# Two DRAM tables instead of four for the adding transfers of routed expert results

### What does this kernel compute?

```python
tki = jax.lax.top_k(masked, TOPK)[1]                       # TOPK = 8 of E = 32
...
combine = (jax.nn.one_hot(tki, E, dtype=tkw.dtype) * tkw[..., None]).sum(1)
g = jax.nn.silu(jnp.einsum('th,eih->tei', h, w_gate))
u = jnp.einsum('th,eih->tei', h, w_up)
routed = jnp.einsum('tei,ehi->th', g * u * combine[:, :, None], w_down)
sg = jax.nn.silu(h @ sh_gate.T)
shared = sg * (h @ sh_up.T) @ sh_down.T
return (routed + shared).reshape(B, S, Hd)
...
x = x + _L1_ffn_ref(_layernorm(x, axis=-1), L1_ffn_gate_w, ...)
```

### What was edited?

The number of tables goes from four to two. Block b adds to table b mod 2, so its transfer waits for that of block b - 2, where it waited for that of block b - 4. Two tables fewer are filled with zeros ahead of the last stage and loaded at its end, and VectorE adds two quarters with one instruction in place of three.

```diff
@@ -196,7 +196,7 @@
-NACC = 4
+NACC = 2
@@ -1585,9 +1585,7 @@
             for q in range(B):
                 tiles = slice(NI * q, NI * (q + 1))
                 dve.wait_ge(g(f"sums_in{q}"), 16 * NACC)
-                nc.vector.tensor_tensor(m["sum"][:, 2, tiles, :], m["sum"][:, 2, tiles, :], m["sum"][:, 3, tiles, :], ALU.add)
-                ch.link(nc.vector.tensor_tensor(m["sum"][:, 0, tiles, :], m["sum"][:, 0, tiles, :], m["sum"][:, 1, tiles, :], ALU.add))
-                nc.vector.tensor_tensor(m["sum"][:, 0, tiles, :], m["sum"][:, 0, tiles, :], m["sum"][:, 2, tiles, :], ALU.add).then_inc(g("summed"), 1)
+                nc.vector.tensor_tensor(m["sum"][:, 0, tiles, :], m["sum"][:, 0, tiles, :], m["sum"][:, 1, tiles, :], ALU.add).then_inc(g("summed"), 1)
```

### What did one profiled run look like?

How to read it: one execution, slowest core, us unless ns; L and a number is a source line. 1 busy time by engine, 2 the same in 40 slices (tenths; PEclk the granted TensorE clock), 3 DMA queues, 4 the chain that set the end, 5 groups by cost and what they waited for, 6 DMA issues and landing times.

```text
span 3892.8 us, 62762 instructions
## 1 busy us (share of the span) xinstructions
PE 3428.0 (88%) x21828; PEld 1669.9 (43%) x21953; DVE 2417.1 (62%) x6385; ACT 1803.4 (46%) x3597; POOL 509.3 (13%) x451
## 2 busy tenths in 40 slices
PE   4999989997999989997999989997999889996992
PEld 1353445343353445343353445343352445344782
DVE  5568566755568576754568576854668576853553
ACT  1754544451755544451755534442755434442441
POOL 0000020003000020003000020003000020006885
PEclk9999999998999999998999999998999999997996
DMA  5413001304413001314313001314313201846997
GB/s 175 139 45 69 20 2 48 49 24 156 131 46 68 20 2 48 49 49 144 123 41 68 20 4 47 48 58 150 115 39 64 90 8 47 235 163 166 161 162 171
DMA packets 184289, 317.60 MB, mean 82 GB/s; under 512 B 29972, under 2 KB 139412, under 8 KB 178580
## 3 DMA queue, kind: packets, MB, share of 16 engines
q1 hardware_dynamic: 154920, 273.50, 25.2%
q0 software_dynamic: 29040, 39.86, 5.8%
HBM read 176.94 MB, written 116.70 MB: 75 GB/s over the span
## 4 chain that ended last, share of the span: by engine, by line
PE 67%; DVE 19%; ACT 4%; issue 4%; another core or an unknown queue 3%; DMA 1%; SPq 1%; PEldq 1%; POOL 0%; POOLq 0%; PEld 0%; DVEq 0%; ACTq 0%
PE ps L605 7%; PE ps L588 7%; PE ps L428 5%; DVE mx L771 5%; PE ps L532 4%; PE ps L1861 4%; PE ps L1467 3%; PE ps L1799 3%; PE ps L593 2%; PE ps L484 2%; DVE ps L768 2%; PE ps L1782 2%; PE ps L1482 2%; PE ps L1867 2%
## 5 line engine op out<-in xcount | busy, mean ns | idle before, releaser
L709 ACT ACTIVATE PT<-ps 128x512 f32<-128x512 f32 (+2 forms) x1280 | 643.8, 564 | 328.0 <-PE ps L593 125.6
L771 DVE TENSOR_REDUCE mx<-ps 128x1 f32<-128x512 f32 (+3 forms) x768 | 430.8, 618 | 79.0 <-PE ps L532 42.2
L588 PE MATMUL ps<-QS,KS 99*128 99x512 bf16 (+2 forms) x1280 | 419.0, 368 | 11.9 <-ACT PT L709 8.7
L532 PE MATMUL ps<-KS,QS 96*128 96x512 bf16 (+3 forms) x1280 | 392.2, 368 | 17.9 <-DVE mx L771 7.0
L768 DVE CUSTOM_DVE_ANT_0 ps<-ps,mneg 128x512 f32<-128x512 f32 x512 | 340.8, 718 | 82.0 <-PE ps L532 79.0
L406 POOL TENSOR_TENSOR rstd<-mv,half 128x4 f32<-128x4 f32 x20 | 20.3, 1015 | 2800.4 <-DVE mv L373 2800.4
L605 PE MATMUL ps<-PT,VP 128*32 128x512 f32 (+3 forms) x2560 | 373.7, 575 | 0.0
L428 PE MATMUL ps<-mneg,identb 128*128 128x512 bf16 x1163 | 307.9, 390 | 43.5 <-DVE a_fin L1976 15.4
L588 PEld LDWEIGHTS ps<-QS,KS 99*128 99x128 bf16 x1280 | 108.5, 97 | 393.4 <-ACT PT L709 237.3
L1447 POOL DMA_INDIRECT sums<-wbuf,ctxT x159 | 247.7, 1558 | 58.9 <-issue 37.5
L1976 DVE TENSOR_TENSOR a_fin<-a_fin,ps 128x512 f32<-128x512 f32 (+1 forms) x176 | 104.5, 635 | 208.5 <-PE ps L1841 207.2
(11 more groups left out here) (332 smaller groups left out, 6058.2 us busy)
## 6 DMA issues: line engine op xcount, KB each, us to landing
slot_rows<-in_padrows SPq DMA_DIRECT2D x32, 725.0 KB, 20.3
scores<-a_fin SPq DMA_DIRECT2D x64, 256.0 KB
a_fin<-scores SPq DMA_DIRECT2D x32, 512.0 KB, 4.6
KS<-KP SPq DMA_DIRECT2D x240, 64.0 KB, 2.6
g_xb<-slot_rows SPq DMA_DIRECT2D x105, 145.0 KB
a_Y<-in_wA SPq DMA_DIRECT2D x4, 3072.0 KB, 12.4
scores<-a_fin SPq DMA_DIRECT2D x64, 192.0 KB, 2.9
a_fin<-scores SPq DMA_DIRECT2D x12, 1024.0 KB, 7.9
```

The source lines that it names most:

```text
L532: last = nc.tensor.matmul(o, m["QS"][0:KR, h, i * P:(i + 1) * P], m["KS"][0:KR, h, f:f + w], start=True, stop=not c.causal)
L588: last = nc.tensor.matmul(o, m["KS"][0:KST, h, j * P:(j + 1) * P], m["QS"][0:KST, h, q0:S], start=True, stop=plain)
L709: nc.scalar.activation(m["PT"][:, mp % 2, j % 2, e, 0:w], ps[:, SLOTS + n % TURNED, 0:w], ACT.Exp, scale=HD ** -0.5).then_inc(g("exp"), 1)
L771: nc.vector.tensor_reduce(m["mx"][:, h % 2, i, f // BANK:f // BANK + 1], ps[:, k % SLOTS, 0:w], AX.X, ALU.max, negate=True).then_inc(g("sl ...
```

### How fast was the old version?

| what | value |
|---|---|
| time, median of 3 runs | 3900.93 us |
| the profiled execution's own time | 3894.54 us |
| its span | 3892.8 us |
| busy share: TensorE, VectorE, ScalarE, GpSimd | 88%, 62%, 46%, 13% |
| adding transfers (L1447): first and last start | 3560.7 and 3855.4 us |
| adding transfers: count, GpSimd's busy time | 159, 247.7 us |
| loads of the tables (L1433): first and last start, KB each | 3859.3 and 3876.7 us, 512 |

### What was expected?

The prediction took GpSimd to bound the kernel where the change acts, at 1.86 us per adding transfer. A cost of 28 us less a gain of 13.5 us made it 14 us slower, 3915 us, 8 times in 10 between 3890 and 3944.

### Faster or slower?

Slower: a run takes 1.9% more time than it did.

The kernel with two tables took 3972.95 us (median of 8 runs, 3966.94 to 3976.47) against 3900.26 us before (8 runs): ratio 1.019, 95% interval 1.0179 to 1.0202, some 73 us slower by the medians. The forecast was 3915 us, between 3890 and 3944 us: the direction was right, the size much too small.

What follows compares the result with a forecast made beforehand.

Steps and rivals of the forecast that it cites:

- GpSimd bounds the expert stage: Expert stage: GpSimd sends one adding transfer every 1.86 us without a break; TensorE runs ahead and isn't the limit.
- The end gives about 13.5 us: Kernel end: about 12 us less loading, 2.4 us fewer additions, stores giving a little back; gain about 13.5 us.
- GpSimd starts 0.28 us after what it waits for: Adding transfers: restart 0.28 us after a release, so two take 3.97 us, not 3.72; 19 us over 157.
- A landing takes 0.2 us longer while the DMA engines load rows: Adding transfers during row loads: landing probably some tenths of a us later; 0.2 us over 130 transfers costs 13 us.
- middle case: Adding transfers: the cost taken for waiting for the last but one, 28 us, before the gain at the end.
- The strongest way to the other side: Adding: release 0.1 us, landing 3.6 to 3.69, loss under 5 us; 9 us faster, 3892 us; over 0.2% faster: chance 0.20.

### Why the direction was right and the size wrong

The main cause of the outcome: an adding transfer that waits for the last but one can start only after that one has landed and GpSimd has restarted. This takes about 4.85 us for two transfers where GpSimd's own pace is 3.72 us, and 158 such steps cost 88.6 us; the shorter end gives 13.6 us back. With four tables and this wait alone the kernel was 93 us slower (ratio 1.0238, 1.0221 to 1.0255) with the same spacing, 2.425 us against 2.426; with the shorter end alone (two of four tables loaded and added) it was 13 us faster.

- *GpSimd bounds the expert stage, at one adding transfer every 1.86 us.* Right. When the wait slowed GpSimd to one every 2.43 us, the stage followed, and TensorE, once 24 result buffers were full, slowed to the same 17 blocks per 40 us.
- *The end gives about 13.5 us: 12 of loading, 2.4 of additions, a little lost to stores.* Right: 13.6 us in the trace. A quarter's load took 2.99 us, not 5.97.
- *GpSimd starts 0.28 us after what it waits for.* Wrong, and this is the step that failed. After a landing it takes 0.74 us: 0.04 us until the wait is over, 0.70 until the next transfer starts. The 0.28 us came from one row of another sort of wait: the second transfer of the stage waits for VectorE's result alone, for no landing. In the changed kernel that same transfer again began 0.28 us after VectorE's write (3569.07 to 3569.35 us), while the transfers that waited for a landing took 0.74 us. The trace before held a row nearer to that, the first transfer, which began 0.82 us after the write that released it had ended:

```profile
3559.44 0.48 DVE L1584 TENSOR_SCALAR wbuf<-ps,x 128x256 f32<-128x256 f32 x1
...
3560.74 1.61 POOL L1447 DMA_INDIRECT sums<-wbuf,ctxT  x1 [10.32 <-DVE wbuf L1584]
```

With 0.74 and the landing of 3.69 us, two transfers take 4.43 us, 0.35 us more for each, 56 us over 157, where the forecast had 19. The restart alone is 36 us of it (0.46 us for two transfers). With each transfer waiting for the one just before it, the whole cycle stood bare at 4.49 us in the quiet stretch at the end, after the last row load; by the forecast's terms it would be 3.97.
- *A landing takes 0.2 us longer while the DMA engines load rows, 13 us over 130 transfers, two to a cycle.* Right in kind, half the size. In the changed kernel the first 128 steps, up to the last row load, were 2.46 us apart and the last 30 steps 2.26 us: 0.41 us more for two transfers, 26 us in all. So of the 88.6 us about 63 are the wait itself (2.26 us against 1.87, over 158 steps) and 26 the row loads, where the forecast had 19 and 13 and then took 28 of that 32 as a middle case. With one transfer in the air the cycle was only 0.28 us longer in the busy stretch (4.76 us against 4.49). From a transfer's start to the end of the wait for it, 4.14 us passed on average in the first 120 waits of the changed kernel and 4.04 us in the kernel in which each transfer waits for the one just before it, 3.79 us in both in the quiet stretch; the longest landing in the chain of the changed kernel took 5.44 us. Rows were also loaded faster beside two transfers than beside one (DMA engines 0.65 to 0.79 busy against 0.34 to 0.57), so what the second transfer adds by itself is not separated.
- *The strongest way to the other side: a release in 0.1 us.* The runs contradict it; no restart after a landing took under 0.7 us in the three kernels whose transfers wait for the last but one or for the one just before.

The Trainium skill, DMA: Bandwidth & Descriptors, section "Anatomy of one DMA — SWDGE (gpsimd) path", puts most of a transfer's fixed cost of about 2.0 us into the receipt of the last write, ahead of the semaphore; an estimate by its formula for 128 KB is 2.3 us. The trace is near that only if it is counted from the end of GpSimd's part: the last transfer of the kernel before landed 2.13 us after GpSimd was done with it (3.69 less 1.56), and 3.69 us after its start. No run here shows the share of the receipt. The Trainium skill, Perfetto Trace Analysis, section "DMA Instruction — SWDGE (GPSIMD)", says that the profiler's end of such an instruction is the end of descriptor making and not of the data's movement. The trace agrees in so far as GpSimd's 1.55 us of a transfer after the change had ended 2.31 us before the landing that released the next one to the table (begun at 3908.13, landed at 3911.99).

The spacing against how far back the wait reaches, beside what a cycle of 4.71 us shared among so many transfers, or 1.86 us where that is more, would give:

| waits for the transfer | measured spacing, us | 4.71 us shared, at least 1.86 |
|---|---|---|
| just before | 4.71 | 4.71 |
| two before | 2.43 | 2.36 |
| three before | 1.95 | 1.86 |
| four before | 1.87 | 1.86 |

The simple rule is 0.07 to 0.09 us short for two and three. With three tables the timeline shows single late landings holding up a transfer, which GpSimd, at its least spacing of 1.86 us, doesn't make up; with two, longer landings while rows were loaded have a part in it. How the 0.07 us divide was not tried. Three tables therefore lost 13.4 us in the adding, gained 7.4 at the end, and came out 0 to 8 us slower than four.

### What carries over to other kernels?

For transfers that must wait for an earlier one, price the cycle as landing plus the issuer's restart, divided by the number in the air, and compare it with the issuer's own pace. Take the restart from rows of the same sort of wait, and from more than one: 0.28 us after a written result was not the 0.74 us after a landing. Leave room above the mean: three tables had 5.58 us (three times 1.86) for a cycle of 4.71 us on average, and still lost 13.4 us to late landings. When a trace names a releaser, look for a stretch in which that event is absent; if the gap stays the same, something else set it.

### What did the runs show of the hardware?

GpSimd started an indirect transfer 0.30 us after its last one where nothing was to be waited for, but about 0.73 to 0.76 us after a landing that it did wait for, in three kernels and in busy and quiet stretches alike. With each transfer waiting for the one just before it, 153 of 158 transfers began 0.69 to 0.72 us after their wait was over, and the other five 1.1 to 2.0 us after it; why is not known. The second transfer of the stage began 0.28 us after VectorE's write in all five kernels in which it waits for no landing, and the first 0.82 us after it in all six. In the traces the first transfer and those that wait for a landing have a wait instruction of their own ahead of them, the second has none; that this instruction makes the difference is a guess and was not tried, nor what the 0.70 us after it consist of. Landings of a 128-row adding transfer took 3.6 to 3.9 us in the quiet stretch and up to 5.44 us in the changed kernel while rows were loaded, with the DMA engines only 0.65 to 0.79 busy.
